# The fp4 feed-forward layer of a fused transformer kernel: gate and up from split operands in one-pass products

**Profile.** How to read it: one execution, slowest core, us unless ns; L and a number is a source line. 1 busy time by engine, 2 the same in 40 slices (tenths; PEclk the granted TensorE clock), 3 DMA queues, 4 the chain that set the end, 5 groups by cost and what they waited for, 6 DMA issues and landing times. The chain is left out here.

```text
span 1483.4 us, 32397 instructions
## 1 busy us (share of the span) xinstructions
PE 1387.0 (93%) x13590; PEld 903.2 (61%) x13602; DVE 1077.7 (73%) x2206; ACT 582.4 (39%) x1225; POOL 141.1 (10%) x107
## 2 busy tenths in 40 slices
PE   9999999999999997999988999999989988978898
PEld 5677777777777775345566444444456555677443
DVE  5477777777788787864675967776578777675787
ACT  2444444444444444122125111111288886034543
POOL 2200000000000000320000000000000002254800
PEclk9999999999999999999999999999999999999999
DMA  7333443344344434200015200000055554100000
GB/s 259 113 127 99 126 138 118 108 135 164 126 140 128 127 99 134 97 1 2 3 39 199 114 0 0 0 0 0 0 219 203 209 196 129 74 3 1 8 22 29
DMA packets 50324, 136.81 MB, mean 92 GB/s; under 512 B 10973, under 2 KB 15837, under 8 KB 44042
## 3 DMA queue, kind: packets, MB, share of 16 engines
q1 hardware_dynamic: 50186, 134.82, 26.7%
HBM read 117.73 MB, written 17.07 MB: 91 GB/s over the span
## 5 line engine op out<-in xcount | busy, mean ns | idle before, releaser
L734 ACT ACTIVATE l0x_prob<-l0x_prob,l0x_negmax 128x512 f32<-128x512 f32 x128 | 90.9, 712 | 175.5 <-DVE l0x_negmax L801 175.5
L592 PE MATMUL bank<-l0x_ctxT,l0x_upper_k 128*128 128x512 f32 x256 | 106.7, 417 | 1.3 <-PEq L270 1.3
L605 PE MATMUL bank<-l0x_upper_v,l0x_ctxT 128*128 128x512 f32 x256 | 104.7, 409 | 0.0
L607 PE MATMUL bank<-l0x_upper_v,l0x_ctxT_lower 128*128 128x512 f32 x256 | 100.8, 394 | 0.0
L594 PE MATMUL bank<-l0x_ctxT,l0x_lower_k 128*128 128x512 f32 x256 | 100.8, 394 | 0.0
L606 PE MATMUL bank<-l0x_lower_v,l0x_ctxT 128*128 128x512 f32 x256 | 100.5, 393 | 0.0
L593 PE MATMUL bank<-l0x_ctxT_lower,l0x_upper_k 128*128 128x512 f32 x256 | 100.4, 392 | 0.0
L1121 ACT ACTIVATE l1x_prob<-l1x_prob,l1x_negmax 128x512 f32<-128x512 f32 x128 | 91.0, 715 | 0.0
L1170 DVE CUSTOM_DVE_ANT_0 l1x_prob<-bank,l1x_zeros 128x512 f32<-128x512 f32 x128 | 80.8, 688 | 13.9 <-PE bank L1036 13.9
L1051 PE MATMUL bank<-ident,l1x_prob 128*128 128x128 f32 x512 | 79.1, 287 | 12.5 <-ACT l1x_prob L1121 8.4
L2122 ACT ACTIVATE f_silu<-bank 128x512 f32<-128x512 f32 (+1 forms) x24 | 13.5, 562 | 190.4 <-PE bank L2049 184.1
(11 more groups left out here) (329 smaller groups left out, 2922.3 us busy)
## 6 DMA issues: line engine op xcount, KB each, us to landing
l0x_whole<-in_turned_context SPq DMA_DIRECT2D x16, 1024.0 KB, 5.4
l1x_KT<-in_turned_context SPq DMA_DIRECT2D x16, 1024.0 KB, 7.3
l1x_ctx<-in_ctx SPq DMA_DIRECT2D x16, 1024.0 KB, 4.8
fp_weight<-l0x_weight_piece SPq DMA_DIRECT2D x24, 352.0 KB, 4.7
f_raw<-fp_weight SPq DMA_DIRECT2D x3, 2816.0 KB, 18.6
l0x_abs_piece<-in_L_ffn_w_gate SPq DMA_DIRECT2D x16, 512.0 KB, 4.5
l0x_abs_piece<-in_L_ffn_w_up SPq DMA_DIRECT2D x16, 512.0 KB, 5.4
l0x_abs_piece<-in_L_ffn_w_down SPq DMA_DIRECT2D x16, 512.0 KB, 4.3
```

What stands on the lines that cost most here:

```text
L592: nc.tensor.matmul(bank[:, :], w.upper_k[:, kc, cols], c, start=kc == 0, stop=False)
L605: nc.tensor.matmul(bank[:, :], c, w.upper_v[:, kc, :], start=kc == 0, stop=False)
L607: last = nc.tensor.matmul(bank[:, :], c_lower, w.upper_v[:, kc, :], start=False, stop=kc == CH - 1)
L734: nc.scalar.activation(w.prob[r][:, :], w.prob[r][:, :], ACT.Exp, scale=-1.0, bias=w.negmax[:, p:p + 1], accum_out=w.rowsum[:, b % 2, p:p ...
```

**Starting point.**

| what | value |
|---|---|
| median of 3 runs | 1485.62 us (1484.85 to 1492.74) |
| the profiled execution | 1485.19 us, its span 1483.4 us |
| PE / PEld / DVE / ACT / POOL busy over the span | 93% / 61% / 73% / 39% / 10% |
| granted TensorE clock over the span | 0.985 of full |
| end of the recurrence, 770 to 802 us | PE busy 28.35, DVE 12.52, ACT 8.81 |
| weights turned, 802 to 818 us | PE busy 14.98, DVE 13.36, ACT 12.69; clock 1.00 |
| a stretch of the tiles, 960 to 990 us | PE busy 29.09, DVE 21.30, ACT 3.81; clock 1.00 |

**Task.**

```python
x = x + _L0_attn_ref(_layernorm(x), ...)                 # wkv is its last part
x = x + _L0_ffn_ref(_layernorm(x), w_gate, w_up, w_down) # the fp4 layer, inner width 1408
x = x + _L1_xattn_ref(_layernorm(x), ctx_1024, ctx_1024)

def fp4_quant_dequant(x):          # blocks of 16 along the last dim
    scale = max(max(abs(xb)) / 6.0, 1e-12)
    xn = xb / scale
    return _GRID[searchsorted(_MID, abs(xn))] * sign(xn) * scale

def fp4_linear(x, w):
    return einsum('bsk,nk->bsn', fp4_quant_dequant(x), fp4_quant_dequant(w))

gate = fp4_linear(x, w_gate); y = fp4_linear(x, w_up)
h = silu(gate) * y
return fp4_linear(h, w_down)
```

**Modification.** Gate and up weights and tokens are kept as an upper part (a copy rounded to F32R) and a lower part (the rest). Three one-pass products replace one fp32 product. The weights of gate are turned first, those of up between the gate products of tile 0, those of down between its up products. Tile 0 is normalised and quantised inside `wkv`, the moments of most tiles too. Loops over tiles are unrolled; VectorE waits for the hidden turn only before the step that writes `hq`; the loads of context for the next stage are split: the keys of batch 0 at the layer's start, three more after the last gate and up product, and the buffers of the next stage move accordingly.

```diff
 def wkv(nc, g, w, loads, tokens_w):
@@ ScalarE, behind turned_copy(3)
+            act.wait_ge(first_eps, 1)
+            nc.scalar.activation(g.rstd[:, 1, 0:1], g.rstd[:, 0, 0:1], ACT.Sqrt).then_inc(first_std, 1)
@@ VectorE
-                      6: [(add_out, 2)]}
+                      6: [(add_out, 2), (first_variance, 0)]}
...
+                if t == 9:
+                    first_normalise()
+                    first_steps(0, 5)
+                if t == 11:
+                    for k in range(1, 5):
+                        moments(k)
+                if t == 12:
+                    moments(5)
                 if t >= 9:
                     add_out(t - 5)
+                if t == 9:
+                    first_steps(5, Q_STEPS)
+            moments(6)
 def fp4_layer(...):
+GATE_BANKS, UP_BANKS = (0, 1, 2, 3, 4, 5, 7), (4, 5, 7, 3)
+UPS_FIRST = 3
+DOWN_AT = {0: 2, 1: 1, 2: 1, 3: 2, 4: 1, 5: 1, 6: 2, 7: 1, 8: 1}
+TOKENS_AT = 9
@@ SyncE
-            sp.wait_ge(weight_turned, len(FP4_PIECES))
             loads(sp)
+            sp.wait_ge(gate_up_full, TILES * R)
+            late_loads(sp)
@@ GpSimd
-                nc.gpsimd.tensor_copy(w.xq[:, :], g.XN[:, t, :]).then_inc(xq_ready, 1)
+                nc.gpsimd.tensor_scalar(w.xq[:, :], g.X[:, t, :], g.mean_var[:, t, 0:1], g.rstd[:, 2, t:t + 1],
+                                        ALU.subtract, ALU.mult).then_inc(xq_ready, 1)
@@ TensorE
+            def three_products(t, bank, upper, lower, r, kc):
+                at, n = N0[r]
+                cols = slice(at, at + n)
+                nc.tensor.matmul(bank[:, 0:n], w.x_upper[t % 2][:, kc, :], upper[:, kc, cols], start=kc == 0, stop=False)
+                nc.tensor.matmul(bank[:, 0:n], w.x_upper[t % 2][:, kc, :], lower[:, kc, cols], start=False, stop=False)
+                return nc.tensor.matmul(bank[:, 0:n], w.x_lower[t % 2][:, kc, :], upper[:, kc, cols], start=False, stop=kc == CH - 1)
+            def first_gate():
+                pe.wait_ge(x_lower, 1)
+                pe.wait_ge(gate_lower, IC0)
+                for r in range(R):
+                    for kc in range(CH):
+                        three_products(0, gate[r], w.gate_upper, w.gate_lower, r, kc)
+                        k = UPS_FIRST + r * CH + kc
+                        if k < IC0:
+                            turn_up(k)
+            def first_up():
+                pe.wait_ge(up_lower, IC0)
...
+                        last = three_products(0, up[r], w.up_upper, w.up_lower, r, kc)
...
+                        for _ in range(DOWN_AT.get(r * CH + kc, 0)):
+                            turn_down(n)
...
+                        if r * CH + kc == TOKENS_AT:
+                            pe.wait_ge(down_copied, DOWNS)
+                            turn_tokens(1)
             def gate_up(t):
+                pe.wait_ge(x_lower, t + 1)
                 for r in range(R):
+                    pe.wait_ge(hidden_done, (t - 1) * R + r + 1)
...
-            turn_weights()
-            turn_tokens(0, work[0])
-            gate_up(0, True)
-            turn_tokens(1, work[0])
-            over_tiles(pe, body)
+            turn_tokens(0)
+            for r in range(IC0):
+                turn_gate(r)
+            for r in range(UPS_FIRST):
+                turn_up(r)
+            first_gate()
+            first_up()
+            for t in range(LAST):
+                gate_up(t + 1)
+                turn_hidden(t)
+                if t + 2 < TILES:
+                    turn_tokens(t + 2)
+                out_product()
+            last_tile()
@@ ScalarE
+            upper_tokens(0)
+            for r in range(IC0):
+                act.wait_ge(gate_turned, r + 1)
+                nc.scalar.activation(w.gate_upper[:, :, r * P:(r + 1) * P], chunks(gate_turn_bank(r)[:, :]),
+                                     ACT.Copy).then_inc(gate_upper, 1)
...
+            for n in range(DOWNS):
+                down_copy(n)
+            upper_tokens(1)
+            for r in range(R):
+                silu(0, r)                       # waits for down_turned, DOWNS
@@ VectorE
+            def gate_rest(r):
+                dve.wait_ge(gate_upper, r + 1)
+                cols = slice(r * P, (r + 1) * P)
+                nc.vector.tensor_tensor(w.gate_lower[:, :, cols], chunks(gate_turn_bank(r)[:, :]),
+                                        w.gate_upper[:, :, cols].bitcast(F32), ALU.subtract).then_inc(gate_lower, 1)
...
-                    if not first and r == 0:
-                        dve.wait_ge(turn_full, t * R)
                     for q in range(Q_STEPS):
...
+                        if q == Q_STEPS - 1 and t > 0 and r == 0:
+                            dve.wait_ge(turn_full, t * R)
                         quantise(q, w.hq[:, at:at + n], w.h[:, at:at + n], n).then_inc(step, 1)
+                        if r == 1 and q == 4 and 0 < t < LAST:
+                            lower_tokens(t + 1)
...
+            for r in range(IC0):
+                gate_rest(r)
+                if r == 3:
+                    lower_tokens(0)
+            for r in range(IC0):
+                up_rest(r)
+                if r == 5:
+                    deviations()
+            second_tile()
+            tokens(1)
+            lower_tokens(1)
+            hidden(0)
+            for t in range(LAST):
+                if t + 2 < TILES:
+                    tokens(t + 2)
+                hidden(t + 1)
...
```

More of the change, by code:

```diff
@@ L949, in _, with keys_load, context_load, first_keys @@
             add_out(TILES - 1, 1)
-def context_loads(d, w, batches):
-    def loads(sp):
[L955 to L958, removed]
+def keys_load(sp, d, w, b):
+    sp.dma_start(w.KT[b][:, :, :], d.ctxT[b]).then_inc(w.keys_loaded[b], 16)
+def context_load(sp, d, w, b):
+    sp.dma_start(w.ctx[b][:, :, :], context(d)[b]).then_inc(w.ctx_loaded[b], 16)
+def first_keys(d, w):
+    def loads(sp):
+        keys_load(sp, d, w, 0)
+    return loads
+def first_contexts(d, w):
+    def loads(sp):
+        context_load(sp, d, w, 0)
+        keys_load(sp, d, w, 1)
+        context_load(sp, d, w, 1)
     return loads
@@ L1747, in _, with wkv @@
                 receptance(j)
-def wkv(nc, g, w, loads):
+def wkv(nc, g, w, loads, tokens_w):
     s = lambda n: g.sems.take(f"wkv_{n}")
@@ L1936, in fp4_loads, with fp4_layer @@
     return loads
[L1941 to L1959, removed]
+FP4_DOWN = [(r, at, n) for r in range(CH) for at, n in N0]
+GATE_BANKS, UP_BANKS = (0, 1, 2, 3, 4, 5, 7), (4, 5, 7, 3)
+UPS_FIRST = 3
+DOWN_AT = {0: 2, 1: 1, 2: 1, 3: 2, 4: 1, 5: 1, 6: 2, 7: 1, 8: 1}
+TOKENS_AT = 9
 HEAD_TILES = TILES - 1
-def fp4_layer(nc, g, w, loads):
+def fp4_layer(nc, g, w, loads, late_loads):
     s = lambda n: g.sems.take(f"ffn0_{n}")
-    xq_ready, xq_step, xq_full, x_ready = s("xq_ready"), s("xq_step"), s("xq_full"), s("x_ready")
+    xq_ready, xq_step, xq_full, x_upper, x_lower = s("xq_ready"), s("xq_step"), s("xq_full"), s("x_upper"), s("x_lower")
+    gate_turned, up_turned, down_turned = s("gate_turned"), s("up_turned"), s("down_turned")
+    gate_upper, gate_lower, up_upper, up_lower, down_copied = (s("gate_upper"), s("gate_lower"), s("up_upper"), s("up_lower"),
+                                                               s("down_copied"))
     gate_up_full, silu_done, hidden_done = s("gate_up_full"), s("silu_done"), s("hidden_done")
     step, turn_full, turned, out_full, x_done = s("step"), s("turn_full"), s("turned"), s("out_full"), s("x_done")
[L1974 to L1977, removed]
+    stats_done, aggr_done, var_eps, std_done, rstd_done = (s(f"ln_{n}") for n in ("stats", "aggr", "var_eps", "std", "rstd"))
     head_aggr, head_eps, head_std, head_rstd, head_normed, rows_turned, rows_copied = (
@@ L1982, in fp4_layer @@
     LAST_OUT, HEAD_BANKS = work[0], up + gate + [work[1]]
[L1984 to L2001, removed]
+    LAST = TILES - 1
+    DOWNS = len(FP4_DOWN)
+    gate_turn_bank = lambda r: g.bank[GATE_BANKS[r % len(GATE_BANKS)]]
+    up_turn_bank = lambda r: g.bank[UP_BANKS[r % len(UP_BANKS)]]
+    down_turn_bank = lambda n: work[(n + 1) % 2]
+    chunks = lambda ap: ap.rearrange("p (c n) -> p c n", n=P)
     with nc.Block() as block:
@@ L2005, in _ @@
         def _(sp):
-            sp.wait_ge(weight_turned, len(FP4_PIECES))
             loads(sp)
+            sp.wait_ge(gate_up_full, TILES * R)
+            late_loads(sp)
         @block.gpsimd
         def _(pool):
-            pool.wait_ge(normed, TILES)
-            with pool.Fori(1, TILES) as t:
+            pool.wait_ge(rstd_done, 1)
+            for t in range(2, TILES):
                 pool.wait_ge(xq_full, t)
-                nc.gpsimd.tensor_copy(w.xq[:, :], g.XN[:, t, :]).then_inc(xq_ready, 1)
+                nc.gpsimd.tensor_scalar(w.xq[:, :], g.X[:, t, :], g.mean_var[:, t, 0:1], g.rstd[:, 2, t:t + 1],
+                                        ALU.subtract, ALU.mult).then_inc(xq_ready, 1)
@@ L2035, in turn_tokens, with turn_gate @@
```

(224 more changed lines are left out.)

162 lines of the change are left out of this document (70 added, 92 removed).

**After the run.** The edit saved 1.3% of the run time.

The kernel after takes 1467.57 us (median of 4 runs, 1466.26 to 1468.58) against 1485.83 us (4 runs): ratio 0.9869, 95% interval 0.9850 to 0.9888, or 18.3 us less.

The account below looks back on a forecast made before the run. TensorE was taken to bound the fp4 layer: six tiles at 3.2 us save 19.2, less 2.7 for tile 2's late tokens, is 16.5 us, giving 1469 us, range 1463 to 1477.

Parts of the forecast that it names:

- TensorE bounds the layer: fp4 layer: TensorE sets one tile's cycle of 31.32 us, 18.89 of it gate and up; VectorE has slack.
- The cycle falls by 3.2 us: Gate and up products of a tile: 15.7 us as one-pass products, 3.2 less, for a cycle of about 28.1.
- The tokens of tile 2 come late by 2.7 us: At the first hidden turn, near 858 us: tile 2's tokens are late by some 2.7 us, taken off the saving.
- The first two tiles gain nothing: Layer's start: splitting gate takes 10.6 us before the first product; the first hidden turn stays near 858 us.
- Quantising tile 0 in the recurrence fills idle time: Recurrence before the layer: quantising tile 0 there uses idle time but ends that stage about 0.7 us later.
- Tile 1 waits for the silu table and the first hidden multiply, 2.5 us: Before the first hidden turn: tile 1 waits 2.5 us for the table and that multiply.
- VectorE doesn't take over: Each fp4 tile cycle: VectorE needs 17.0 us hidden, 5.4 tokens, 2.1 rest, 24.5 in all, under about 28.1.
- The end of the layer is TensorE's in the same order, and the late context loads fit under it: End of the fp4 layer: TensorE's work in unchanged order, with the late context loads fitting under it; no size given.
- The strongest way to a slower kernel: First tile's 35 us: idle time of the split start halves TensorE's granted clock, adding about 28 us, giving 1497 us.

Follow-up runs that it names:

- the stall filled: Kernel after, plus four unused fp32 products of 512 columns on TensorE while it waits for tile 2's tokens; 1467.32 us.
- the silu table early: Kernel after, plus one unused single-column silu on ScalarE while it waits for the first down piece, so the table loads there; 1466.74 us.

**Why the prediction was right, and where two terms in it were off.**

Main cause. TensorE set the fp4 layer's pace, and the gate and up products of one tile of 128 tokens fell from 18.89 us in fp32 to 15.1 us in three one-pass products, so the cycle of a tile, from one turn (transpose) of hidden rows to the next, fell from 31.32 to 27.51 us. Over the six cycles between the first and the seventh hidden turn that is 6 x 3.81 = 22.9 us; the first cycle, 5.4 us longer than the others, took back 5.4, and 0.1 because it had been a little shorter than the others before; what stood ahead of the first hidden turn gave 1.9 and the tail 0.4; the stages behind the layer took 0.7 us more. The sum is 19.0 us in the profiles; in the medians it is 18.3 us, 1485.83 to 1467.57 us. The forecast was 1469 us.

- "TensorE bounds the layer": right. With one fp32 product per chunk in the changed kernel, all else as in the change, the cycle was 31.24 us and the time 1489.03 us, no better than before. Without the pace of the products the rest of the change, the splitting included, gains nothing in sum.
- "The cycle falls by 3.2 us": mis-sized. It fell by 3.81. The product of 384 columns had been estimated at 0.19 us, for want of a row, and takes 0.173; that of 512 columns had been read as 0.232 from the first attention and takes 0.229. By six cycles that is 3.7 us too little gain.
- "The tokens of tile 2 come late by 2.7 us": right, but not the whole price. TensorE waited 3.44 us where a usual cycle waits 0.58, so the tokens were 2.9 us late. The low clock that came with the wait had no term in the forecast. The granted clock fell to its 1.2 GHz level in the gap and stayed there for an estimated 4.2 us of the down product, by the clock of 0.81 between 866 and 868 us; that product took 11.70 us instead of 9.61. The first cycle was 32.91 us against 27.51, so the term was 5.4 and not 2.7, 2.9 for the late start and 2.5 for the clock. In profiles of three edited kernels the same wait of 3.44 us gave a first cycle of 31.93 to 32.08 us, 4.4 to 4.6 too long, so the clock's part varies from 1.6 to 2.5 us. With products put into the gap the clock stayed at 2.4 GHz and the cycle was 1.85 us shorter; with tile 2 quantised earlier it was 27.57 us and the kernel took 1462.62 us.
- These two misses, 3.7 us of gain and 2.7 us of loss, nearly cancel. That was luck, and the total was good partly for that reason.
- "The first two tiles gain nothing": nearly. The first hidden turn came 1.9 us earlier (856.36 against 858.22). The split of gate took 9.2 us from the layer's start and not 10.6, mostly because VectorE's twelve subtractions go at 0.60 us each and not at 0.70; the gate products with up's turns took 11.3 us (11.4 forecast), the up products with down's turns 13.4 (14.3). The other way, the layer began 1.7 us later, where 0.7 was forecast.
- "Quantising tile 0 in the recurrence fills idle time": supported. Put back into the layer, this quantising delayed the first gate product by 4.2 us from the layer's start, and the kernel took 1471.53 us. What it costs the recurrence stays open: with the same recurrence the layer began between 802.60 and 804.83 us in eight kernels, and at 802.62 in the one without the quantising.
- "Tile 1 waits for the silu table and the first hidden multiply, 2.5 us": right, 2.37 us, and with the table, a load of 1.28 us, fetched earlier, the first hidden turn came 1.34 us sooner behind the first gate product. The Trainium skill, "ScalarE: Activation LUTs", section "What ACT_TABLE_LOAD costs", gives about 1283 ns for the load, and this case's trace agrees with 1.28 us. It adds a drain of about the same size, which the row behind the load doesn't show: silu starts 0.02 us after its end.
- "VectorE doesn't take over": right. With one product of three left out the mean cycle was 24.0 us, where TensorE alone would make 22.46, and VectorE had no wait in it; so VectorE's limit is near the forecast's 24.5 and clear of 27.5.
- "The end of the layer is TensorE's in the same order, and the late context loads fit under it": right within a microsecond. From the seventh hidden turn to the next stage's first product it took 30.47 us where it had taken 30.91; from there to the end it was 407.1 us where it had been 406.4. What the later loads have in these 0.7 us was not tried apart.
- The strongest way to a slower kernel, the low clock over the first tile's 35 us for 28 us more, did not come: the granted clock was 1.00 in the stretches from 802 to 858 us. The low clock came later, with the token stall, and cost 2.5 us in that profile and 1.6 to 1.7 in the three others.

**What to carry to other kernels.**

Where TensorE sets the pace, an fp32 product costs two records of 0.43 us for 512 columns and three one-pass products cost 3 x 0.229; that is worth 20% of those products and only 12% of the cycle they stand in, so first add up what else is in it. Then look at the first turns of the loop: when one engine's share shrinks, a chain that was just in time (here the next tile's tokens) becomes a stall, and the clock lost with the stall cost 1.6 to 2.5 us here, beside the 2.9 us of the stall itself. Here VectorE's idle gap just ahead of the loop, 7.5 us, had room for that work.

**What was not expected of the hardware.**

A wait of 3.44 us on TensorE, 2.9 us more than usual, cost 4.4 to 5.4 us of time, as above. With two products of three, behind a wait of 2.23 us, the granted clock read 0.50 from 932 to 934 us, after the products had started again, and the down product took 11.30 us instead of 9.61.

GpSimd takes 2.07 us to normalise a tile where VectorE takes 0.55. While it ran (862.89 to 864.96 us), one of VectorE's steps that usually takes 0.43 us took 0.78:

```profile
823.97 0.55 DVE L2318 TENSOR_SCALAR f_xq<-X,mean_var,rstd 128x512 f32<-128x512 f32 x1
...
862.89 2.07 POOL L2055 TENSOR_SCALAR f_xq<-X,mean_var,rstd 128x512 f32<-128x512 f32 x1 [23.88 <-PE bank L2102]
...
864.45 0.78 DVE L147 TENSOR_SCALAR f_qpow<-f_qxn 128x512 int32<-128x512 int32 x1
865.27 0.43 DVE L149 TENSOR_SCALAR f_qpow<-f_qpow 128x512 f32<-128x512 f32 x1
```

The same step took 0.80 us beside GpSimd in the profile with the stall filled and 0.78 with the silu table early. Beside GpSimd's next four runs of this trace VectorE's steps kept their usual times. That the two engines hindered each other is a reading of these rows; no run here tried it apart.

The granted clock in the recurrence differed between profiles of kernels with the same recurrence (780 to 790 us: 1.00 after, 0.83 with the stall filled). It does not explain the start of the layer: at 0.83 that lay at 802.60 us in one kernel and at 804.83 in another, and what moves it stays open. Gains of one or two microseconds are therefore read here from distances within a trace and not from the whole time.
